# Whole loads for x 4 to x 6 in rows of 32 KB, with the first products of the last batch one iteration later

## The diff under test

The loads of batches 4, 5 and 6 become one transfer each, of 4096 KB, issued once both halves of the place are stored. x and y are laid out in DRAM so that a partition's 16 chunks of a batch lie together: a whole load has rows of 32 KB; the loads and stores of halves keep rows of 16 KB (8 KB for the pieces of batches 0 and 7). The products `bx(7, 0)` and `bx(7, 1)` leave iteration 5 and stand in iteration 6, behind `updates(6, 0)`.

```diff
-            for n in range(SLOTS * XH, NB * XH):
-                load_x(n // XH, n % XH)
+            for b in range(SLOTS, LAST):
+                load_whole_x(b)
+            load_x(LAST, 0)
+            load_x(LAST, 1)
...
+            def load_whole_x(b):
+                for h in range(XH):
+                    sp.wait_ge(stored[b % SLOTS][h], 16 * PIECES[b - SLOTS])
+                sp.dma_start(chunks(b, 0, C), x[b, :, :, :].rearrange("p c t -> p (c t)")).then_inc(x_whole[b - SLOTS], 16)
...
-                if q % HQ == 0:
+                if SLOTS <= b < LAST:
+                    if q == 0:
+                        pe.wait_ge(x_whole[b - SLOTS], 16)
+                elif q % HQ == 0:
                     pe.wait_ge(x_in[b % SLOTS][q // HQ], (b // SLOTS + 1) * 16)
...
             for b in range(NB):
                 updates(b, 0)
+                if b + 1 == LAST:
+                    bx(LAST, 0)
+                    bx(LAST, 1)
                 if b + 1 < NB:
                     bx(b + 1, 2)
                     bx(b + 1, 3)
...
-                if b + 2 < NB:
+                if b + 2 < LAST:
                     bx(b + 2, 0)
                 updates(b, 3)
...
-                if b + 2 < NB:
+                if b + 2 < LAST:
                     bx(b + 2, 1)
...
-        "x": x.reshape(NB, S, XH, C // XH, P).transpose(0, 2, 4, 3, 1),
+        "x": x.reshape(NB, S, C, P).transpose(0, 3, 2, 1),
```

More of the change, by code:

```diff
@@ L15, in lora_ffn @@
 def lora_ffn(nc, x, ids, head, b_tab, w_gq, w_main, up, y):
-    NB, XH, _, HC, S = x.shape
-    C = XH * HC
+    NB, _, C, S = x.shape
+    XH = 2
+    HC = C // XH
     AW = C * P
@@ L96, in lora_ffn @@
         x_in = [[sem(f"x_in{i}_{h}") for h in range(XH)] for i in range(SLOTS)]
+        x_whole = [sem(f"x_whole{b}") for b in range(SLOTS, LAST)]
         stored = [[sem(f"stored{i}_{h}") for h in range(XH)] for i in range(SLOTS)]
@@ L143, in half_in_dram @@
         def half_in_dram(t, b, h, first=0, end=HC):
-            return t[b, h, :, first:end, :].rearrange("p c t -> p (c t)")
+            return t[b, :, h * HC + first:h * HC + end, :].rearrange("p c t -> p (c t)")
         @block.sync
@@ L502 @@
     C = D // P
-    XH = 2
     E, _, RE = down.shape
@@ L541 @@
     y = r.results[0]["out_y"]
-    return y.transpose(0, 4, 1, 3, 2).reshape(NB, S, D)
+    return y.transpose(0, 3, 2, 1).reshape(NB, S, D)
```

## The computation

```python
Bx = einsum('bni,bri->bnr', x, B[ids])           # rank 16
h = einsum('bnr,bor->bno', Bx, A[ids])
base = einsum('bsi,oi->bso', h, W_org)
q = einsum('bi,ki->bk', h.mean(axis=1), Wq)
coeffs = softmax(einsum('bk,ek->be', q, lora_keys) / sqrt(K))
hd = einsum('bsi,eir->bser', h, lora_down)
delta = einsum('be,bser,ero->bso', coeffs, hd, lora_up)
y = x + base + delta
```

## Where the time went without the edit

| what | value |
|---|---|
| time, median of 3 runs | 230.91 us (230.36 to 230.99) |
| profiled execution: its time, its span | 230.6 us, 228.8 us |
| TensorE busy | 207.1 us (91%) |
| VectorE busy | 83.5 us (37%) |
| DMA: bytes, mean rate | 95.65 MB, 418 GB/s |
| DMA queue of the loads (q1) | 61.95 MB |
| DMA queue of the stores (q10) | 33.56 MB |
| loads of x | 16 of 2048 KB, median 16.7 us from issue to landing |
| stores of y | 12 of 2048 KB, median 18.1 us; 8 of 1024 KB, median 6.3 us |
| granted clock, mean | 0.928 |

### One profiled run, no edit

How to read it: one execution, slowest core, us unless ns; L and a number is a source line. 1 busy time by engine, 2 the same in 40 slices (tenths; PEclk the granted TensorE clock), 3 DMA queues, 4 the chain that set the end, 5 groups by cost and what they waited for, 6 DMA issues and landing times.

```text
span 228.8 us, 2489 instructions
## 1 busy us (share of the span) xinstructions
PE 207.1 (91%) x1088; PEld 72.0 (31%) x1088; DVE 83.5 (37%) x105; ACT 24.8 (11%) x62; POOL 3.0 (1%) x12
## 2 busy tenths in 40 slices
PE   7499999999999999999999999897759959999780
PEld 2245554343444333323232232221211221232220
DVE  1000000000010000249498494974724493088590
ACT  2000010001100000222120221201300220120100
POOL 0000040000000000000000000000000000000000
PEclk9769999999999999999999999999976995899955
DMA  7999999999999999999999999999999999999897
GB/s 248 428 430 433 420 440 418 435 427 427 438 421 421 438 421 424 441 418 415 428 431 427 427 430 434 415 435 424 427 435 424 434 427 427 435 407 404 375 411 322
DMA packets 7498, 95.65 MB, mean 418 GB/s; under 512 B 832, under 2 KB 832, under 8 KB 832
## 3 DMA queue, kind: packets, MB, share of 16 engines
q1 hardware_dynamic: 4608, 61.95, 64.0%
q10 hardware_dynamic: 2880, 33.56, 34.7%
HBM read 61.95 MB, written 33.55 MB: 417 GB/s over the span
## 4 chain that ended last, share of the span: by engine, by line
PE 70%; DMA 21%; DVE 5%; ACT 0%; issue 0%; SPq 0%
PE y_ps L215 25%; PE y_ps L297 11%; DMA out_y<-xs 10%; PE bx_ps L251 10%; PE m_ps L282 10%; DMA xs<-in_x 7%; PE y_ps L207 7%; DVE xs L448 5%; DMA xs<-in_w_gq 3%; PE m_ps L273 3%; PE bx_ps L258 2%; PE y_ps L208 2%; PE m_ps L264 1%; PE y_ps L227 0%; ACT m_sb L397 0%
## 5 line engine op out<-in xcount | busy, mean ns | idle before, releaser
L448 DVE TENSOR_TENSOR xs<-y_ps,xs 128x1024 f32<-128x1024 f32 x64 | 75.0, 1219 | 46.5 <-PE y_ps L297 46.3
L215 PE MATMUL y_ps<-xs,head_sb 128*128 128x512 f32 x128 | 57.6, 599 | 0.0
L297 PE MATMUL y_ps<-xr,m_sb 16*128 16x512 f32 x256 | 45.7, 702 | 1.2 <-ACT m_sb L397 0.7
L251 PE MATMUL bx_ps<-xs,b_sb 128*32 128x512 f32 x256 | 33.3, 619 | 9.4 <-DMA xs<-in_x 9.4
L215 PEld LDWEIGHTS y_ps<-xs,head_sb 128*128 128x128 f32 x128 | 23.5, 190 | 31.0 <-issue 30.9
L282 PE MATMUL m_ps<-up_sb,g_scaled 128*16 128x512 f32 x256 | 31.3, 622 | 0.0
L297 PEld LDWEIGHTS y_ps<-xr,m_sb 16*128 16x128 f32 x256 | 14.5, 198 | 30.5 <-DVE xs L448 13.2
L207 PE MATMUL y_ps<-xs,head_sb 128*128 128x512 f32 x32 | 19.1, 683 | 3.1 <-DMA xs<-in_w_gq 3.1
L251 PEld LDWEIGHTS bx_ps<-xs,b_sb 128*32 128x32 f32 x256 | 6.7, 109 | 27.0 <-issue 24.9
L282 PEld LDWEIGHTS m_ps<-up_sb,g_scaled 128*16 128x16 f32 x256 | 7.0, 102 | 23.9 <-issue 21.1
L471 DVE COPY p_sb<-y_ps 128x512 f32<-128x512 f32 x2 | 1.4, 692 | 30.2 <-PE y_ps L215 30.2
(11 more groups left out here) (33 smaller groups left out, 37.4 us busy)
## 6 DMA issues: line engine op xcount, KB each, us to landing
xs<-in_x SPq DMA_DIRECT2D x16, 2048.0 KB, 16.7
out_y<-xs ACTq DMA_DIRECT2D x12, 2048.0 KB, 18.1
xs<-in_w_main SPq DMA_DIRECT2D x8, 2048.0 KB, 17.6
out_y<-xs ACTq DMA_DIRECT2D x8, 1024.0 KB, 6.3
xs<-in_w_gq SPq DMA_DIRECT2D x4, 1280.0 KB, 11.6
up_sb<-in_up SPq DMA_DIRECT2D x2, 2048.0 KB, 22.0
head_sb<-in_head SPq DMA_DIRECT2D x1, 1104.5 KB, 5.0
xs<-in_b_tab SPq DMA_DIRECT2D x1, 1024.0 KB, 13.5
```

Source lines behind the costliest of these rows:

```text
L215: mm = nc.tensor.matmul(y_ps[:, j * S:(j + 1) * S], a_sb[:, n, :], w_ring[:, at, j * S:(j + 1) * S], start=(n == 0), stop=(n == C - 1))
L251: mm = nc.tensor.matmul(bx_ps[at:at + TILE, :], b_sb[:, b, c * R:c * R + TILE], chunks(b, c), start=(c < 4), stop=(c >= C - 4))
L297: mm = nc.tensor.matmul(y_ps[:, bank * S:(bank + 1) * S], m_sb[rows, b % 2, i * P:(i + 1) * P], xr[rows, b % 2, :], start=True, stop=True)
L448: nc.vector.tensor_tensor(at, y_ps[:, pair:pair + 2 * S], at, ALU.add).then_inc(y_added, 1)
```

## Measured

The edit cost 4.2% of the run time.

The changed kernel takes 240.26 us (median of 6 runs, 239.23 to 241.32), beside 230.59 us for the kernel before (6 runs): a ratio of 1.0417, 95% interval 1.0397 to 1.0438. It is 9.7 us slower. The profiled execution took 240.61 us with a span of 238.8 us, 10.0 us more than before.

What follows compares the result with a forecast made beforehand. Full DMA engines and TensorE's wait for x were taken as the bound: x 6 lands 7.5 us later, the chain shrinks from 60.3 to 54.2 us, so the span ends 1.4 us later; forecast 232.3 us, range 228.5 to 236.5 us.

Steps and rivals of the forecast that it cites:

- the rest of the chain: From batch 6's first products to the span's end: 60.3 us before, less two savings, 54.2 us, ending near 230.2 us.
- the main mechanism: Load of x 6 starts only when both halves are stored; TensorE waits for all of it, 7.5 us later.
- The rows of 32 KB: Whole loads beside store rows of 16 KB: loads should get about two thirds of the DMA engines.
- The load of x 6: Starts near 161 us, moves 4.19 MB in about 14.7 us, lands near 176 us.
- loads at half the rate: If loads kept half the rate, x 6 would land near 181 us and the time be about 237 us.
- the wait for batch 7: TensorE's wait of 2.80 us at 188.64 us, expected to go as those products now stand behind other work.
- The clock saving: Batch 7's products after the wait: 9.8 us at slow clock against 6.5 us for the same products, expected saved.
- The other side: Undisturbed stores end sooner, x 6 lands by 172 us, time about 228 us; faster by over 0.3% had chance 0.27.

## Looking back

### Why the kernel became slower, and by more than forecast

The forecast was 232.3 us, slower, for these steps: the whole load of x 6 is issued near 161 us and lands near 176 us; the rest of the chain then takes 54.2 us; so the span grows by 1.4 us. It grew by 10.0 us. The direction and the main mechanism were right. The step that failed is the size of two terms: the whole load took 18.93 us where 14.7 us were forecast, and the rest of the chain 57.3 us where 54.2 us were.

**The main cause.** The first products of the last batch but one (batch 6) start at 181.51 us instead of 168.50 us, because its x now comes as one transfer of 4 MB. With halves put back, and the layout and moved products kept, they start at 168.78 us and the kernel takes 230.55 us, 1.0013 times the kernel before (0.9989 to 1.0037). The whole load costs in two ways. It is issued only when both halves of its place are stored: halves that are issued as late as that, otherwise as in the kernel with halves put back, start the products at 174.62 us and take 234.36 us. And TensorE needs all 4 MB where it needed 2 MB to begin: halves issued early, of which TensorE awaits both, start the products at 176.97 us and take 235.91 us. Counted from 168.50 us that is 6.1 + 8.5 = 14.6 us of delay; both parts in one transfer with rows of 16 KB gave 15.7 us (184.15 us).

**The rows of 32 KB, right.** The forecast had the loads get two thirds of the engines when their rows are twice as long as those of the stores. The changed kernel shows 1.11 MB beside 0.62 MB in 4 us, with 34 and 38 packets; with rows of 16 KB on both sides it was 0.79 and 0.79 MB. The Trainium skill, "DMA: Bandwidth & Descriptors", section "Queues, rings and completion order", says that a DMA engine takes turns between the queues it has work for, a packet at a time. The trace agrees in that the turns are counted in pieces and not in bytes. This gave back 2.6 us, from 184.15 to 181.51 us, and did not outweigh the delay.

**The load of x 6, the first mis-sized term: 14.7 us forecast, 18.93 us measured.** The forecast had it issued near 161 us, from 19.6 us of transfer for each batch and about a microsecond of issue. It was issued at 162.44 us, and at 161.38 and 161.51 us in the two other kernels with three whole loads, so that this step missed by 1.4 us only. The transfer missed by 4.2 us. The forecast took 4.19 MB at two thirds of 428 GB/s and nothing else. From 165 us to the landing the loads' queue did move 4.55 MB in 16.4 us, 277 GB/s on average over stretches with and without stores beside it, close to those two thirds. But two things came on top. By 165 us, 2.56 us after the issue, the queue had moved only 0.13 MB. And of the 4.68 MB that it moved up to the landing 0.49 MB were not of x 6, but of the next load in the same queue, issued at 168.49 us; at 277 GB/s they are worth about 1.8 us, by estimate. So x 6 landed at 181.38 us instead of 176 us. That is where the forecast put it for loads at half the rate, 181 us and about 237 us in all, but by coincidence: with rows of equal size, and so about half the bytes for the loads, the load took 22.50 us and the products started at 184.15 us.

**What the chain took after that, the second: 54.2 us forecast, 57.3 us measured.** The forecast took 2.80 us off, for the wait for batch 7 that the moved products were to avoid, and 3.3 us for the slow clock that followed this wait. The wait did go, but not because of the move: with whole loads and the products at their old place they start without a wait too, at 198.44 us. The clock saving did not stay: with the moved products TensorE's granted clock fell to 0.64 from 199.2 to 202 us and to 0.61 from 216.5 to 219 us, and the two groups of 32 products there took 5.26 and 5.02 us instead of 3.62 us, together 3.0 us. With whole loads and the products at their old place both groups took 3.62 us, the granted clock was 1.00 from 199 to 204.8 us and from 212.3 to 219 us, and the chain took 235.1 - 180.91 = 54.2 us, the forecast to a tenth, though without the move that the forecast credited; that kernel takes 237.76 us, 1.0325 times the kernel before. So beside whole loads, at 240.26 us with the move, the move itself costs 2 to 2.5 us. Ahead of the first fall TensorE went through updates at VectorE's pace, 2.25 us for 8 products (by the profile's count) that take 1.14 us elsewhere; at their old place the products of batch 7 stand right ahead of these updates, which then take 1.14 us. But the slow updates are not enough for a fall. The kernel with the products at their old place has them one iteration later, at 212.3 us, with no fall. And with whole loads in rows of 16 KB, where TensorE's program is that of the changed kernel, the first of the two groups took 3.62 us behind the same slow updates. What exactly lets the clock fall stays open.

**The other side.** The faster case of the forecast, x 6 landed by 172 us and 228 us in all, needed stores that end sooner when undisturbed. They did run nearly alone for a while (from 141 to 145 us they had 1.61 of 1.70 MB). But the store that x 6 waited for was issued only at 146.62 us, once x 4 had come and TensorE had gone on, and took 15.76 us beside the load of x 5. In the kernel before, too, the second half of x 6 could be issued only at 161.75 us.

### What to carry to other kernels

When transfers and products share a ring of places, the size of a load sets two delays at once: how late it may start, and how much must land before work begins. Here a better share of the engines paid back 2.6 of 15.7 us. Before a merge, look up when the last store of the place lands in the trace, and how much of the data the consumer needs at first. And do not take a load's time as its bytes over its rate: here a start of 2.56 us with 0.13 MB moved, and 0.49 MB of the next load in the queue, made 18.93 us of 14.7 us.

### What the hardware showed that was not expected

Two queues with work shared the DMA engines about by the number of rows: 64% of the bytes went to the queue with rows of 32 KB beside 16 KB, half with equal rows. A wide row thus worked as a priority. It did not keep the rows of a load ahead of those of the next load in its queue: 0.49 MB of the next one were moved before the first had landed.

The granted clock of TensorE fell in a stretch without any wait for x: after 2.2 us of updates at VectorE's pace and with TensorE busy throughout by the profile, it was 0.64 in the next 2.8 us. The same updates had no fall behind them in three other places: with whole loads in rows of 16 KB, with halves put back (at 185.74 us), and with the products of batch 7 at their old place (at 212.30 us), the group behind them took 3.62 us.
